# Repacking the operands of per-token score products: Q in runs of 32 bytes, K interleaved by 4 octets

**Profile.** The page is one execution under the profiler, slowest core; times in us unless marked ns, Lnnn a source line. Parts: engine busy times, 40 slices in busy tenths (PEclk is TensorE's granted clock), DMA queues, the critical chain, the costliest instruction groups (busy, mean ns, idle before and its releaser), DMA issues.

```text
span 1846.1 us, 32768 instructions
## 1 busy us (share of the span) xinstructions
PE 1800.1 (98%) x11328; PEld 947.7 (51%) x11328; DVE 1413.6 (77%) x2018; ACT 1088.4 (59%) x1520; POOL 997.5 (54%) x868
## 2 busy tenths in 40 slices
PE   1999999999999999999999999999999999999999
PEld 0555454555545555454555545555454554545554
DVE  7787786868868687786868878687786868868675
ACT  4774656647465574755647465574655746566573
POOL 2165573745737365573645737456473654737455
PEclk9999999999999999999999999999999999999999
DMA  7021221303122131222203122131221313122021
GB/s 290 17 76 47 69 58 57 68 23 80 50 66 57 30 80 45 68 51 58 68 27 80 51 63 57 33 81 45 68 51 41 77 35 79 46 68 57 24 67 47
DMA packets 293630, 113.43 MB, mean 61 GB/s; under 512 B 274016, under 2 KB 274016, under 8 KB 293088
## 3 DMA queue, kind: packets, MB, share of 16 engines
q1 hardware_dynamic: 293600, 113.04, 22.9%
HBM read 29.10 MB, written 16.78 MB: 25 GB/s over the span
## 4 chain that ended last, share of the span: by engine, by line
PE 94%; DVE 3%; issue 2%; ACT 1%; DMA 0%; POOL 0%; DVEq 0%; ACTq 0%; POOLq 0%
PE proj L328 26%; PE ud L398 24%; PE ud L345 23%; PE sc L370 13%; PE ov L381 3%; PE tp L357 3%; PE tp L315 2%; DVE region L671 0%; PE ud L408 0%; DVE region L680 0%; PE tp L302 0%; DVE region L618 0%; DMA x_next<-in_L_attn_x_dram 0%; ACT region L879 0%; ACT wdT L843 0%
## 5 line engine op out<-in xcount | busy, mean ns | idle before, releaser
L328 PE MATMUL proj<-wq,xT 128*128 128x512 f16 x2304 | 531.7, 380 | 20.5 <-issue 20.5
L398 PE MATMUL ud<-wdT,region 128*128 128x512 f16 x2048 | 501.1, 380 | 0.0
L345 PE MATMUL ud<-xT,wuT 128*128 128x512 f16 x2048 | 480.0, 379 | 2.0 <-ACT region L879 2.0
L1089 POOL TENSOR_TENSOR region<-region 128x512 f16<-128x512 f32 x256 | 325.6, 1277 | 122.7 <-ACT region L916 122.1
L328 PEld LDWEIGHTS proj<-wq,xT 128*128 128x128 f16 x2304 | 225.8, 99 | 288.6 <-issue 23.5
L345 PEld LDWEIGHTS ud<-xT,wuT 128*128 128x128 f16 x2048 | 198.1, 99 | 219.2 <-ACT region L879 3.8
L916 ACT CAST region<-region 128x512 f16<-128x512 f32 x256 | 159.2, 622 | 248.2 <-DVE region L660 248.2
L398 PEld LDWEIGHTS ud<-wdT,region 128*128 128x128 f16 x2048 | 192.0, 100 | 186.0
L370 PE MATMUL sc<-region 128*128 128x128 f16 x1024 | 281.6, 410 | 2.3 <-DVE region L660 2.1
L1100 POOL TENSOR_TENSOR region<-region 128x512 f32<-128x512 f32 x112 | 143.0, 1276 | 234.5 <-DVE region L680 234.5
L671 DVE TENSOR_SCALAR region<-region 128x1024 f16<-128x1024 f32 x128 | 134.8, 1053 | 167.7 <-ACT region L879 167.7
(11 more groups left out here) (127 smaller groups left out, 2114.1 us busy)
## 6 DMA issues: line engine op xcount, KB each, us to landing
region<-region SPq DMA_DIRECT2D x384, 128.0 KB, 2.9
x_next<-in_L_attn_x_dram SPq DMA_DIRECT2D x16, 1024.0 KB, 5.3
region<-region SPq DMA_DIRECT2D x256, 64.0 KB, 2.3
out_dram<-region SPq DMA_DIRECT2D x64, 256.0 KB, 2.0
region<-in_L_ffn_w_up_dram SPq DMA_DIRECT2D x4, 1024.0 KB, 15.4
region<-in_L_ffn_w_down_dram SPq DMA_DIRECT2D x4, 1024.0 KB, 15.0
region<-in_L_attn_W_qkv_dram SPq DMA_DIRECT2D x4, 768.0 KB, 8.4
bias<-in_L_attn_b_qkv_dram SPq DMA_DIRECT2D x1, 768.0 KB, 11.7
```

The lines of the kernel that those rows point to most:

```text
L328: last = pe.matmul(proj[n % 2][:], xT[:, part, c, i * P:(i + 1) * P], wq16[:, wpart, c, col * C:(col + 1) * C], start=(k == 0), stop=(k == ...
L345: last = pe.matmul(ud[f % 2][:], wuT[:, c, f * P:(f + 1) * P], xT[:, part, c, :], start=(c == 0 and part == 0), stop=(c == CC - 1 and part ...
L398: last = pe.matmul(ud[i % 2][:], hT[:, part, f, i * P:(i + 1) * P], wdT[:, f, :], start=(f == 0 and part == 0), stop=(f == FC - 1 and part ...
L1089: pool.tensor_tensor(a_lo[:, 4 * j:4 * j + 4].rearrange("p a b -> p (a b)"), af[:, j % 2], a_hi[:, 4 * j:4 * j + 4].rearrange("p a b -> p ...
```

**Timings so far.**

- median of 3 runs: 1847.9 us (1847.12 to 1848.06)
- profiled execution: span 1846.1 us; its own device time is not listed apart from the three runs
- granted TensorE clock: 1.000 (mean over the span)
- TensorE, products: 1800.1 us busy, 98%
- TensorE, weight loads: 947.7 us, 51%
- VectorE: 1413.6 us, 77%
- ScalarE: 1088.4 us, 59%
- GpSimd: 997.5 us, 54%
- chain that ended last: 94% TensorE, of it scores 13% of the span
- hardware DMA queue: 293,600 packets, 113.04 MB, 22.9% of 16 engines

**Task.**

```python
xn = _layernorm(x)
# attention, per token n: H = 16 heads, D = 32
qkv = (xn @ W_qkv + b_qkv).reshape(B, N, 3, H, D)
q, k, v = qkv[:, :, 0], qkv[:, :, 1], qkv[:, :, 2]
q = q * SCALE
k = softmax(k, axis=-1)
attn = einsum('bnhd,bngd->bnhg', q, k)
out = einsum('bnhg,bngd->bnhd', attn, v)
# feed-forward: weights made ternary, rows scaled by their rms
h = gelu(ternary_linear(xn, w_up))
x = x + out + ternary_linear(h, w_down)
```

**Change tried.** Two changes of layout, each with its own permutation matrix (`order` becomes `k_order` and `q_order`) in the transposes. K is interleaved by 4 octets instead of 8: the elements of one octet stand 8 bytes apart instead of 16, and the spread of K has 16 runs of 128 bytes per partition in place of 8 of 256. Q is no longer interleaved: an octet is 8 runs of 16 elements (32 bytes), read in the order q, a, g; the copy on ScalarE that fills `rows` moves pairs of elements, and the spread of Q is one run of 2048 bytes per partition in place of 8 of 256. The products, their number and their order on TensorE stay.

```diff
+    K_LANES = 4
+    K_SETS = OCT // K_LANES
             def spread_k(s, i):
-                src = rows[:, 0].rearrange("p (x n) -> p x n", x=8)
-                dst = KT[:, i % 2].rearrange("p (x a n) -> p a x n", x=8, a=2)
+                src = rows[:, 0].rearrange("p (x n) -> p x n", x=4 * K_SETS)
+                dst = KT[:, i % 2].rearrange("p (x a n) -> p a x n", x=4 * K_SETS, a=2)
             def spread_q(s, i):
-                src = rows[:, 1].rearrange("p (x n) -> p x n", x=8)
-                dst = QT[:, i % 2].rearrange("p (x a n) -> p a x n", x=8, a=2)
+                src = rows[:, 1]
+                dst = QT[:, i % 2].rearrange("p (a n) -> p a n", a=2)
...
-                    last = pe.transpose(tp[j][:, m * P:(m + 1) * P], src, order[:])
+                    last = pe.transpose(tp[j][:, m * P:(m + 1) * P], src, (k_order, q_order)[j][:])
             def scores(s, i, j):
...
-                k_oct, q_oct = (t[:, i % 2].rearrange("p (i c l) -> p i l c", i=2, l=8)[:, j // 2] for t in (KT, QT))
+                k_oct = KT[:, i % 2].rearrange("p (i c l) -> p i l c", i=K_SETS, l=K_LANES)
+                q_oct = QT[:, i % 2].rearrange("p (a n q g) -> p n q a g", a=2, n=OCT, q=4)
                 for m in range(4):
-                    last = pe.matmul(sc[:, m], k_oct[:, 4 * (j % 2) + m], q_oct[:, 4 * (j % 2) + m], start=True, stop=True)
+                    n = 4 * j + m
+                    last = pe.matmul(sc[:, m], k_oct[:, n // K_LANES, n % K_LANES], q_oct[:, n], start=True, stop=True)
...
-                act.copy(rows[:, j].rearrange("p (x m t) -> p x m t", x=8, m=PAIRED),
-                         tp[j][:].rearrange("p (m x t) -> p x m t", x=8, m=PAIRED)).then_inc(rows_out, 1)
+                if j == 0:
+                    act.copy(rows[:, 0].rearrange("p (x m t) -> p x m t", x=4 * K_SETS, m=PAIRED),
+                             tp[0][:].rearrange("p (m x t) -> p x m t", x=4 * K_SETS, m=PAIRED)).then_inc(rows_out, 1)
+                else:
+                    act.copy(rows[:, 1].rearrange("p (y m u) -> p y m u", y=P // 2, m=PAIRED),
+                             tp[1][:].rearrange("p (m y u) -> p y m u", y=P // 2, m=PAIRED)).then_inc(rows_out, 1)
...
-                for i in range(2):
-                    o3 = order[:, 64 * i:64 * i + 64].rearrange("p (q u l) -> p q u l", q=4, u=2)
-                    pool.affine_select(out=o3, in_=o3, compare_op=ALU.is_equal, fill=0.0, base=-16 * i,
-                                       pattern=[[-32, 4], [-1, 2], [-2, 8]],
+                o3 = k_order[:].rearrange("p (i q u l) -> p i q u l", i=K_SETS, q=4, u=2)
+                for i in range(K_SETS):
+                    pool.affine_select(out=o3[:, i], in_=o3[:, i], compare_op=ALU.is_equal, fill=0.0,
+                                       base=-2 * K_LANES * i, pattern=[[-32, 4], [-1, 2], [-2, K_LANES]],
                                        channel_multiplier=1).then_inc(consts_made, 1)
+                o3 = q_order[:].rearrange("p (n q u) -> p n q u", n=OCT, q=4)
+                pool.affine_select(out=o3, in_=o3, compare_op=ALU.is_equal, fill=0.0, base=0,
+                                   pattern=[[-2, OCT], [-32, 4], [-1, 2]],
+                                   channel_multiplier=1).then_inc(consts_made, 1)
```

More of the change, by code:

```diff
@@ L95, in layer_kernel @@
         minus_ident = sb("minus_ident", [P, P], F16)
-        order = sb("order", [P, P], F16)
+        k_order = sb("k_order", [P, P], F16)
+        q_order = sb("q_order", [P, P], F16)
         ident32 = sb("ident32", [P, P], F32)
@@ L356, in turn_qk @@
                     src = (K16, Q16)[j][:, m].rearrange("p a n -> p (a n)")
-                    last = pe.transpose(tp[j][:, m * P:(m + 1) * P], src, order[:])
+                    last = pe.transpose(tp[j][:, m * P:(m + 1) * P], src, (k_order, q_order)[j][:])
                 last.then_inc(qk_turned, 1)
             def scores(s, i, j):
-                n = 4 * i + j
                 if j == 0:
@@ L365, in scores @@
                     pe.wait_ge(qT_in[i % 2], 192 * s + 96 * (i // 2) + 96)
-                wait_if_any(pe, af_ready, 16 * s + n)
-                k_oct, q_oct = (t[:, i % 2].rearrange("p (i c l) -> p i l c", i=2, l=8)[:, j // 2] for t in (KT, QT))
+                wait_if_any(pe, af_ready, 16 * s + 4 * i + j)
+                k_oct = KT[:, i % 2].rearrange("p (i c l) -> p i l c", i=K_SETS, l=K_LANES)
+                q_oct = QT[:, i % 2].rearrange("p (a n q g) -> p n q a g", a=2, n=OCT, q=4)
                 for m in range(4):
-                    last = pe.matmul(sc[:, m], k_oct[:, 4 * (j % 2) + m], q_oct[:, 4 * (j % 2) + m], start=True, stop=True)
+                    n = 4 * j + m
+                    last = pe.matmul(sc[:, m], k_oct[:, n // K_LANES, n % K_LANES], q_oct[:, n], start=True, stop=True)
                 last.then_inc(sc_done, 1)
@@ L460, in group @@
                             turn_x(s + 1, turned[i, g])
-            pe.wait_ge(consts_made, 7)
+            pe.wait_ge(consts_made, 10)
             for i in range(TILES):
@@ L483, in own_token @@
             def own_token():
-                dve.wait_ge(consts_made, 7)
+                dve.wait_ge(consts_made, 10)
                 dve.tensor_reduce(parity[:], ident32[:].rearrange("p (a u) -> p u a", u=2), AX.X,
@@ L1018, in prepare @@
                 pool.memset(ident[:], 1.0).then_inc(consts_step, 1)
-                pool.memset(order[:], 1.0).then_inc(consts_step, 1)
+                pool.memset(k_order[:], 1.0).then_inc(consts_step, 1)
+                pool.memset(q_order[:], 1.0).then_inc(consts_step, 1)
                 pool.memset(minus_ident[:], -1.0).then_inc(consts_step, 1)
@@ L1022, in prepare @@
                 pool.memset(half[:], 0.5).then_inc(consts_made, 1)
-                pool.wait_ge(consts_step, 5)
+                pool.wait_ge(consts_step, 6)
                 pool.affine_select(out=ident32[:], in_=ident32[:], compare_op=ALU.is_equal, fill=0.0, base=0,
@@ L1038, in prepare @@
                                    pattern=[[-32, 4], [0, 32]], channel_multiplier=1).then_inc(consts_step, 1)
-                pool.wait_ge(consts_step, 6)
+                pool.wait_ge(consts_step, 7)
                 pool.affine_select(out=b3, in_=b3, compare_op=ALU.is_ge, fill=0.0, base=31,
```

**Forecast.** TensorE, busy 98%, was taken as the bound. Faster score pieces free 11.0 us a group, 3.5 is lost, leaving 7.5 in each of 16 groups, 120 in all: 1728 us, between 1680 and 1782 with 8 chances in 10.

**Effect.** Run time went down by 2.2%.

The changed kernel takes 1806.5 us, median of 4 runs (1806.13 to 1806.87), against 1848.0 for the kernel before beside it: ratio 0.9776, 95% interval 0.9762 to 0.9789. It is faster by 41.5 us, a third of what was forecast.

The account below looks back on a forecast made before the run.

Parts of the forecast that it names:

- What bounds the kernel: Whole kernel: TensorE bounds it, busy 98% of the span and 94% of the chain of waits, until another engine ends last.
- The pace of the product: Score products: the strided moving Q sets the pace; 228 ns falls to about 55, a piece saves 0.69 us, 256 save 177.
- The slow K load as a brake on the sum: Score pieces: if K's load stays slow at about 100 ns, a piece takes 0.40 us and 130 us are saved.
- What is given back: Each of 16 groups: VectorE ends last in full stretches, with Q's row copy on ScalarE; 3.5 us of 11.0 lost.
- Costs of the repack: Spreads and Q's copy: K's spread moves twice the packets, Q's an eighth; the sum stays close and is hardly waited for.
- The way that I saw to a slower kernel: Strided K load sets the pace, Q's finer copy costs ScalarE a microsecond more, 64 times: about 1880 us; slower 0.03.

**Why the prediction was right in its mechanism and wrong in its size.**

**The main cause.** The change frees 177 us of TensorE, and only 41.5 us of it reach the time, because in the middle half of every group of four tiles VectorE's program, with ScalarE in between, was already nearly as long as TensorE's. VectorE masks each piece of scores (a piece is four products in one PSUM bank), and its round, from the first mask of a tile to the first of the next, took 19.74 us before and 19.72 after. The gain came only where VectorE had been waiting for score products: these waits fell from 60.3 to 12.8 us, and in the group that was read they all lie among the down products. With half of one of VectorE's operations (the low f16 part of the GELU's output) left out of both kernels, the same repack is worth 101.4 us.

**What bounds the kernel.** The prediction started from TensorE as the bound, busy 98%. That was half right. TensorE had next to no idle time, but another engine ran 0.3 us behind it: from the first score piece of tile 0 to that of tile 1 TensorE took 20.07 us, VectorE's round 19.74. With half of the low part left out, the kernel before gained 4.9 us, so TensorE was indeed the longer; but the distance to the next limit was a few tenths in 20 us, and a busy share doesn't show it.

**The pace of the product.** The prediction held the strided read of Q for the pace of the score product. Right. With one element of the moving Q every 16 bytes a product of 128 columns took 228 ns, with runs of 32 bytes 55: a piece went from 0.91 to 0.22 us, 0.69 saved as forecast, 177 us over 256 pieces. With Q repacked alone the kernel took 1806.8 us, with K alone 1844.3, against 1848.0 before: Q is all of it. The Trainium skill, "SBUF — State Buffer", section "Specifications (TRN2)", says that SBUF has lines of 16 bytes and that at least two hits in a line are needed for full bandwidth. The runs agree for Q as far as they go: one element per 16 bytes 228 ns, eight per line 55 ns; no run has Q with two. K's load with two elements per line got within a fifth of the dense load, 0.116 against 0.098 us by the means, and with one it took 0.148, so for the load two are not quite the full pace.

**The slow K load as a brake on the sum.** Wrong: I allowed for a piece of 0.40 us if K's load stayed slow at about 100 ns, a figure that no row gave (the mean was 148). With K left at 16 bytes a piece took 0.24 to 0.30 us. The lengths of loads don't add up: four of 0.150 us each were done in 0.33 us (546.95 to 547.28 in that trace), and they overlap the products.

**What is given back.** This is the step that failed. Of the 11.0 us that the faster pieces free in a group I expected 3.5 to be lost again, worked out from 26.5 us in which VectorE was busy 24.2; 8.6 were lost, as only 2.42 were gained. Two things were wrong in it. I compared busy times, and left out VectorE's waits in its own order: it waits 1.63 us in each of the two rounds, and in the first 1.18 more, for a GELU that ScalarE reaches late, and TensorE is not in that loop, so these waits do not shrink when TensorE gets faster (167.7 us in all, before and after). And I took the busy times of the two fullest stretches alone; the limit ran from the first mask to the last, 57 us of a group's 109, and in the down products VectorE was busy 19.45 of 19.89 us.

**Where the 135 us went.** Of the 177 us freed, 135 did not reach the time. TensorE's waits for masks rose from 2.1 to 109.4 us, 107 in all. Its waits for ScalarE's copy of the outputs are 7.7, new. And it is shown busy 158 us less where 177 were freed; I take the 19 between them for the ends of products, which overlap the next product where one follows and count as busy where it waits. That is a reading of the timeline (a piece is shown 0.39 us long where the next product starts after 0.22) and not measured apart. Together 134 of 135.

**The score bank.** The profile names the mask as the releaser, which tempts one to blame the single bank. With a second bank for scores no piece waited for a mask, VectorE's round stayed at 19.74 us, and the kernel took 1805.7 us against 1806.5: the wait only changed its name. That kernel also had a lower granted clock, 0.991 in the mean, after a longer idle of TensorE, and new waits for GpSimd; what a second bank would give without these is not shown.

**Costs of the repack.** Rightly called small. Q's copy in pairs took 1.01 us as before. K's smaller transfers raised the queue's share from 22.9% to 27.1%, and nothing waits for it: with Q alone repacked, at 23.0%, the time is the same. The way that I saw to a slower kernel, K's load as the pace together with a dearer copy of Q, had neither of its two conditions.

**Where the range failed.** It ended at 1782 us. How little room VectorE's program leaves was never worked out from its full rounds, which the trace of the kernel before had. From the first mask of a group to the last VectorE took 57.84 us, of which it waited 3.42 for score products. While its order of work stays, no more than that can come back in a group: 55 us in all, 1793 us at the lowest. By these waits in the whole run, 60.3 us, it is 1788.

**What to carry to other kernels.**

Before crediting an engine's saved time, lay out one full period of the next busiest engine, from an instruction to the same instruction a round later, waits included. Where that period doesn't pass through the engine that gets faster, it is a floor, and the gain is the difference of the two periods, not the saving less some busy share. A wait's named releaser shows who comes last, not what to relieve: a buffer more helps only if the releasing engine has room. And operands that stream into a product should lie in runs, even if the copy that prepares them is cut finer; the pair-wise copy cost nothing here.

**What the runs showed of the hardware that was not expected.**

VectorE's operation for the low part of the GELU's output (L677) takes 1.22 us in some places and 2.07 in others, for the same shape. In the four long ones of the group read here GpSimd has an operation under way that is itself 1.60 or 1.61 in place of 1.16 us. GpSimd in the changed kernel, before VectorE's 543.79 to 545.86:

```profile
543.16 1.61 POOL L1087 TENSOR_TENSOR region<-region 128x512 f16<-128x512 f32 x1
```

And in the same kernel with half of the low part left out, before VectorE's 528.62 to 530.15:

```profile
528.00 1.61 POOL L1088 TENSOR_TENSOR region<-region 128x512 f16<-128x512 f32 x1
```

Taking the short form's length (1.22, and 0.69 with half the columns) back from VectorE's end gives a start of 544.64 and 529.46, in both cases 0.13 to 0.15 us before GpSimd's end. Halving the columns took 0.54 us off and left the excess as it was, 0.85 and 0.84 us. So it looks like a wait for GpSimd's operation rather than a slower rate, about four times a group in the stretches that VectorE limits. The other way round it looks alike: at 510.48 GpSimd takes 1.60 us while VectorE's operation of 509.84 runs its short 1.22, and GpSimd's end less 1.16 is 510.92, 0.14 us before VectorE's end. No run here took GpSimd's operation away, so this is read from two traces and not shown by an experiment.
